# State-space stage: 32 unrolled token-major units instead of eight channel-major turns

## The edit

The stage becomes 32 units, one for each chunk of 128 tokens, written out without a loop. Outputs lie token-major: psY has tokens on its partitions and the 256 inner channels in its columns, so gate, mean square and output projection follow unit by unit. The carried state's part is one product of C with the undecayed state, and VectorE multiplies it by the decay per token. The skip D*x is a product with diag(D) that accumulates in psY. The decays that belong to a token or to a chunk come from three small products per sequence (decs). B and C are convolved together in one group of 128 partitions, straight from PSUM, and C is moved to the lower partitions by a DMA. R, E, M, Xdt, Xs and Btok have two buffers. The gated tile is transposed before the projection, and the inverse root is computed on ScalarE by Ln and Exp. On TensorE and VectorE the body of unit k stands ahead of the opening of unit k+1; the front of the sequence that is 5 steps ahead follows.

The diff, cut; the removed code of the engines is in the listing above.

```diff
-def sequence_turns(eng, turn):
-
-    turn(0, 0)
-    with eng.Fori(0, (BATCH - 2) // 2) as i:
-        turn(2 * i + 1, 1)
-        turn(2 * i + 2, 0)
-    turn(BATCH - 1, 1)
+GROUPS2 = 3
...
+        diagD = sb("diagD", [P, 2, P])
+        Xdt, Xs = sb("Xdt", [P, 2, SHEADS, HD]), sb("Xs", [P, 2, SHEADS, HD])
+        R, E, M = (sb(n, [P, 2, SHEADS, P]) for n in ("R", "E", "M"))
+        psE, psX, psG, psS, psY, psT = (pb(n, [P, 512]) for n in ("psE", "psX", "psG", "psS", "psY", "psT"))
...
+        UNITS2, FRONT = BATCH * TILES, 5
+        steps = range(-FRONT, UNITS2 + 1)
+        is_unit, is_seq = (lambda k: 0 <= k < UNITS2), (lambda b: 0 <= b < BATCH)
+        BC, X0, X1 = 0, 1, 2
+        SIL_BC, SIL_X1, SIL_Z23, SIL_X0, SIL_Z01 = 1, 2, 3, 4, 5
+        silus = lambda b, which: 5 * b + which
+        states = lambda k: (TILES - 1) * (k // TILES) + min(k % TILES + 1, TILES - 1)
...
+            def transpose_input(b):
+                at_least(pe, S.silu, silus(b - 1, SIL_Z23))
+                for j in range(TILES):
+                    last = pe.transpose(psA[:, 0, tok(j)], xn_tok[:, b * TILES + j, :], con["ident"])
+                last.then_inc(S.xt, 1)
+            def front(b, f):
+                if f == 0:
+                    pe.wait_ge(S.xT, b + 1)
+                    at_least(pe, S.silu, silus(b - 1, SIL_Z01))
                     for j in range(TILES):
...
+                        last = pe.matmul(psA[:, 1, j * SHEADS:(j + 1) * SHEADS], xT[:, tok(j)], win[:, WC - SHEADS:WC],
+                                         start=True, stop=True, skip_group_check=True)
                     last.then_inc(S.dtp, 1)
...
+                    pe.matmul(psA[:, 0, :], win[:, 2 * INNER:2 * INNER + P], xT[:, :], start=True, stop=True).then_inc(S.pBC, 1)
+                if f == 1:
+                    pe.wait_ge(S.a, b + 1)
+                    pe.wait_ge(S.u, b + 1)
+                    for i, sums in enumerate((tri, strict, con["ones"])):
+                        last = pe.matmul(psA[:, 1, i * 16:(i + 1) * 16], sums[:, 0:P], a[:, b, :, :], start=True, stop=True,
+                                         skip_group_check=True)
+                    last.then_inc(S.cum, 1)
+                    pe.wait_ge(S.conv, 3 * b + 1)
+                    pe.matmul(psA[:, 0, :], win[:, INNER + P:2 * INNER], xT[:, :], start=True, stop=True).then_inc(S.px1, 1)
+                if f == 2:
+                    pe.wait_ge(S.dec, b + 1)
+                    pe.matmul(psA[:, 1, :], win[:, INNER:INNER + P], xT[:, :], start=True, stop=True).then_inc(S.px0, 1)
+                    pe.wait_ge(S.conv, 3 * b + 2)
+                    project_z(b, 0, 2, S.pz23)
+                if f == 3:
+                    pe.wait_ge(S.conv, 3 * b + 3)
+                    project_z(b, 1, 0, S.pz01)
+            def project_z(b, bank, first, sem):
+                for i in range(2):
+                    last = pe.matmul(psA[:, bank, i * INNER:(i + 1) * INNER], xT[:, tok(first + i)], win[:, 0:INNER],
+                                     start=True, stop=True, skip_group_check=True)
+                last.then_inc(sem, 1)
+            def open_unit(k):
+                b, c = divmod(k, TILES)
+                q, t = b % 2, tok(c)
+                pe.wait_ge(S.R, k + 1)
+                at_least(pe, S.E, k)
+                pe.matmul(psE[:, :], strict[:, :], R[:, k % 2, :, :], start=True, stop=True).then_inc(S.seg, 1)
+                pe.wait_ge(S.silu, silus(b, SIL_X0))
+                at_least(pe, S.Xdt, k)
+                at_least(pe, S.Btok, k)
+                for h in range(2):
+                    pe.transpose(psX[:, h * P:(h + 1) * P], xc[:, q, X0 + h, t], con["ident"])
+                pe.transpose(psX[:, 2 * P:2 * P + SSTATE], xc[0:SSTATE, q, BC, t], con["ident"][0:64, 0:64]).then_inc(S.xtok, 1)
+                pe.wait_ge(S.C, 16 * (b + 1))
+                at_least(pe, S.Gm, k)
+                pe.matmul(psG[:, 0:P], xc[0:SSTATE, q, BC, t], Cs[:, q, t], start=True, stop=True,
+                          skip_group_check=True).then_inc(S.G, 1)
+            def body(k):
+                b, c = divmod(k, TILES)
+                q, t = b % 2, tok(c)
+                if c < TILES - 1:
+                    pe.wait_ge(S.Xs, k + 1)
+                    pe.wait_ge(S.Btok, k + 1)
+                    at_least(pe, S.state, states(k - 1))
+                    pe.matmul(psS[0:SSTATE, 0:INNER], Btok[:, k % 2, :], Xs[:, k % 2, :, :], start=True, stop=True,
+                              skip_group_check=True).then_inc(S.St, 1)
+                at_least(pe, S.y, k)
+                if c:
+                    pe.wait_ge(S.state, states(k - 1))
+                    pe.matmul(psY[:, INNER:2 * INNER], Cs[:, q, t], state[:, (c - 1) % 2, :, :], start=True, stop=True,
+                              skip_group_check=True)
+                pe.wait_ge(S.Xdt, k + 1)
+                pe.wait_ge(S.M, k + 1)
+                for r in range(2):
+                    pe.matmul(psY[:, r * P:(r + 1) * P], xc[:, q, X0 + r, t], diagD[:, r, :], start=True, stop=False,
+                              skip_group_check=True)
+                    for h in (2 * r, 2 * r + 1):
+                        last = pe.matmul(psY[:, h * HD:(h + 1) * HD], M[:, k % 2, h, :], Xdt[:, k % 2, h, :], start=False,
+                                         stop=True, skip_group_check=True)
+                last.then_inc(S.Y, 1)
+            def transpose_gated(k):
+                pe.wait_ge(S.yg, k + 1)
+                at_least(pe, S.ytok, k)
+                for h in range(2):
+                    last = pe.transpose(psT[:, h * P:(h + 1) * P], yg[:, k % 2, h * P:(h + 1) * P], con["ident"])
+                last.then_inc(S.yt, 1)
+            def project_out(k):
+                pe.wait_ge(S.yT, k + 1)
+                for h in range(2):
+                    last = pe.matmul(psT[:, 2 * P:3 * P], ygT[:, h, :], wout[:, h, :], start=h == 0, stop=h == 1, skip_group_check=True)
                 last.then_inc(S.out, 1)
...
+            for k in steps:
+                s, f = divmod(k + FRONT, TILES)
+                if is_unit(k):
+                    body(k)
+                if is_unit(k - 1):
+                    transpose_gated(k - 1)
+                if f == 0 and is_seq(s):
+                    transpose_input(s)
+                if is_unit(k + 1):
+                    open_unit(k + 1)
+                if is_seq(s):
+                    front(s, f)
+                if is_unit(k - 1):
+                    project_out(k - 1)
         @block.scalar
         def _(act):
@@ -1407,190 +1411,207 @@
                 act.add_instruction(mybir.InstLoadActFuncSet(name=nc.get_next_instruction_name(), act_func_set_id=LN_EXP_SET,
                                                              engine=mybir.EngineType.Activation, ins=[], outs=[]))
...
+            def inverse_root(k):
+                act.wait_ge(S.yg, k + 1)
+                step(act, act.activation(junk[:, :], yg[:, k % 2, :], ACT.Square, accum_out=ssq[:, k:k + 1]), S.sq, k + 1)
+                step(act, act.activation(lrs[:, k:k + 1], ssq[:, k:k + 1], ACT.Ln, bias=eps[:, :], scale=1.0 / INNER), S.rl, k + 1)
+                act.activation(rs[:, k:k + 1], lrs[:, k:k + 1], ACT.Exp, scale=-0.5).then_inc(S.rs, 1)
+            def decay(k):
+                act.wait_ge(S.seg, k + 1)
+                at_least(act, S.M, k - 1)
+                act.activation(E[:, k % 2, :, :], psE[:, :].rearrange("p (h i) -> p h i", h=SHEADS), ACT.Exp).then_inc(S.E, 1)
+            def copy_B(k):
+                act.wait_ge(S.Xdt, k + 1)
+                at_least(act, S.St, states(k - 2))
+                act.copy(Btok[:, k % 2, :], psX[:, 2 * P:2 * P + SSTATE]).then_inc(S.Btok, 1)
...
+            def decays(b):
+                act.wait_ge(S.cum, b + 1)
+                act.activation(decs[:, b, :, :, :].rearrange("p i j h -> p (i j h)"), psA[:, 1, 0:48], ACT.Exp).then_inc(S.dec, 1)
...
+            for k in steps:
+                s, f = divmod(k + FRONT, TILES)
+                if is_unit(k + 1):
+                    decay(k + 1)
+                if f == 0 and is_seq(s):
+                    copy_input(s)
+                if is_unit(k - 1):
+                    copy_gated(k - 1)
+                if is_unit(k + 1):
+                    copy_B(k + 1)
+                if is_unit(k - 1):
+                    inverse_root(k - 1)
+                if f == 0 and is_seq(s):
+                    softplus(s)
+                if f == 1 and is_seq(s):
+                    decays(s)
+                if f == 3 and is_seq(s):
+                    gates(s)
...
+            def masked_steps(k):
+                b, c = divmod(k, TILES)
+                pool.wait_ge(S.a, b + 1)
+                at_least(pool, S.seg, k - 1)
+                pool.tensor_tensor(R[:, k % 2, :, :], spread(tri[:, :], 1, SHEADS), spread(a[:, b, c, :], 2, P), ALU.mult).then_inc(S.R, 1)
+            def decayed_state(k):
```

(144 more changed lines are left out.)

226 lines of the change are left out of this document (53 added, 173 removed).

## The program it belongs to

```python
D_MODEL, D_STATE, D_CONV, HEADDIM = 128, 64, 4, 64
D_INNER, NHEADS = 256, 4
zxbcdt = X @ W_in.T
z, xBC, dt = split(zxbcdt)                 # 256, 256 + 2 * 64, 4 columns
dt = softplus(dt + dt_bias)
xBC = silu(causal_depthwise_conv(xBC, conv_w) + conv_b)
x, Bm, Cm = split(xBC)                     # 256, 64, 64
dA = exp(dt * -exp(A_log))
for t in tokens:
    h = h * dA_t + dt_t * Bm_t * x_t       # state of (head, 64, 64)
    y_t = h @ C_t
y = y + D * x
y = y * silu(z)
y = y * rsqrt(mean(y * y) + EPS) * norm_w
return y @ W_out.T
```

## Baseline

| quantity | value |
| --- | --- |
| median of 3 runs | 1949.55 us (1949.24 to 1954.4) |
| the profiled execution's own time | 1944.3 us |
| its span in the profile | 1942.5 us |
| granted TensorE clock, mean of the span | 0.838 of full speed |
| TensorE (PE) busy | 1453.4 us, 75% of the span |
| TensorE weight loads (PEld) busy | 908.2 us, 47% |
| VectorE (DVE) busy | 1225.1 us, 63% |
| ScalarE (ACT) busy | 986.3 us, 51% |
| GpSimd (POOL) busy | 719.6 us, 37% |
| instructions in the span | 31340 |

### Its profile

The page is one execution under the profiler, slowest core; times in us unless marked ns, Lnnn a source line. Parts: engine busy times, 40 slices in busy tenths (PEclk is TensorE's granted clock), DMA queues, the critical chain, the costliest instruction groups (busy, mean ns, idle before and its releaser), DMA issues. The chain is left out here.

```text
span 1942.5 us, 31340 instructions
## 1 busy us (share of the span) xinstructions
PE 1453.4 (75%) x9931; PEld 908.2 (47%) x9931; DVE 1225.1 (63%) x3171; ACT 986.3 (51%) x2106; POOL 719.6 (37%) x738
## 2 busy tenths in 40 slices
PE   3378787288999999999999985348888888750785
PEld 1144444155666666666665554114334433340674
DVE  5788884777777777777777773455555555351564
ACT  4655553466766776666777763343223332150442
POOL 1377775433333333333333330222221122145365
PEclk9666867599999999999999997667878777655897
DMA  1000000111111111111111010430000000002320
GB/s 50 1 1 1 1 1 24 69 26 27 25 26 26 26 26 23 24 26 26 26 26 25 21 23 12 142 94 6 6 1 5 5 0 0 0 1 79 88 59 15
DMA packets 45000, 51.76 MB, mean 27 GB/s; under 512 B 21025, under 2 KB 32163, under 8 KB 44722
## 3 DMA queue, kind: packets, MB, share of 16 engines
q1 hardware_dynamic: 42066, 43.53, 8.6%
q0 software_dynamic: 2784, 6.35, 1.0%
HBM read 17.15 MB, written 11.97 MB: 15 GB/s over the span
## 5 line engine op out<-in xcount | busy, mean ns | idle before, releaser
L938 ACT ACTIVATE a_prob<-a_psS,a_nmax,a_rc 128x128 f32<-128x128 f32 x512 | 192.2, 456 | 123.4 <-DVE a_nmax L1095 121.1
L1023 POOL TENSOR_TENSOR a_qr<-a_cq,a_sq_rot 128x512 f32<-128x512 f32 x64 | 81.5, 1273 | 336.2 <-DVE a_sq_rot L1070 336.2
L773 PE MATMUL a_psA<-s_wqkv,a_hT 128*128 128x512 f32 x384 | 187.9, 627 | 18.0 <-issue 16.6
L1093 DVE TENSOR_REDUCE a_mraw<-a_psS 128x4 f32<-128x512 f32 x128 | 87.8, 686 | 101.3 <-PE a_psS L791 99.6
L1471 POOL TENSOR_TENSOR s_Cdec<-s_dec,s_xc 64x512 f32<-64x512 f32 x32 | 42.4, 1324 | 220.6 <-ACT s_dec L1439 220.6
L427 POOL TENSOR_TENSOR s_root<-s_ss,con_sb 128x4 f32<-128x4 f32 x104 | 104.7, 1007 | 31.4 <-DVE s_ss L384 27.7
L773 PEld LDWEIGHTS a_psA<-s_wqkv,a_hT 128*128 128x128 f32 x384 | 70.5, 197 | 95.9 <-issue 94.1
L520 PE MATMUL s_psY<-s_hC,con_sb 128*128 128x320 f32 x208 | 112.7, 648 | 0.0
L1026 POOL TENSOR_TENSOR a_ck<-a_ck,a_sk_rot 128x512 f32<-128x512 f32 x64 | 81.7, 1276 | 75.5 <-DVE a_sk_rot L1070 75.5
L836 PE MATMUL a_psA<-a_v_skew,a_probT 128*64 128x65 f32 x1024 | 85.2, 226 | 30.6 <-issue 25.5
L867 PE MATMUL a_psT<-a_fnT,s_up 128*128 128x512 f32 x192 | 97.9, 634 | 12.3 <-issue 8.3
(11 more groups left out here) (277 smaller groups left out, 3971.8 us busy)
## 6 DMA issues: line engine op xcount, KB each, us to landing
a_v_skew<-a_v SPq DMA_DIRECT2D x112, 130.0 KB, 2.4
by_expert<-s_pad SPq DMA_DIRECT2D x1, 5050.5 KB, 29.1
e_blk<-by_expert SPq DMA_DIRECT2D x39, 129.5 KB, 2.2
s_wts<-ew SPq DMA_DIRECT2D x8, 515.0 KB, 7.7
a_ft<-y_tok SPq DMA_DIRECT2D x16, 128.0 KB
s_xin<-xn_tok SPq DMA_DIRECT2D x8, 256.0 KB, 2.3
a_ft<-y_tok SPq DMA_DIRECT2D x16, 127.0 KB
s_wqkv<-wqkv SPq DMA_DIRECT2D x1, 1536.0 KB, 8.3
```

Of the source, the lines that this page charges most:

```text
L773: pe.matmul(psA[:, i, :], h, w["wqkv"][:, layer(n), i, :], start=True, stop=True).then_inc(sem, 1)
L938: last = act.activation(prob[:, r, p, :], psS[:, r, p * P:(p + 1) * P], ACT.Exp, bias=nmax[:, r, p:p + 1], scale=rc[:, k % 4, h:h + 1])
L1093: step(dve, dve.tensor_reduce(mraw[:, r, :], psS[:, r, :].rearrange("p (h c) -> p h c", h=PAIRS), AX.X, ALU.max, negate=True), S.mraw, 2 * ...
```

## Forecast, written ahead of the run

TensorE, the fullest engine, was taken to bound the state-space stage: 343 - 81 + 16 = 278 us busy plus 35 idle gives 313 in place of 420, so 1949.5 - 107, about 1843 us; range 1798 to 1893 in 8 of 10 cases.

## On the chip

Faster: a run takes 8.7% less time than it did.

The changed kernel takes 1783.24 us (median of 3 runs, 1776.49 to 1783.38), where the kernel before took 1949.55 us. The ratio of the means is 0.9129, with a 95% interval of 0.909 to 0.9168 (that of the medians is 0.9147). The profiled execution has a span of 1781.6 us.

What follows compares the result with a forecast made beforehand.

Steps and rivals of the forecast that it cites:

- 81 removed: State-space stage, TensorE: broadcast sums (49.1 us) and state products (49.5) go, 24 products (17.8) come; about 81 us less.
- 16 added: State-space stage, TensorE: skip, transposed gated tiles and cumulative sums, less the dropped mean-square products, add 16 us.
- 278 us left: State-space stage: TensorE's busy time after the change, 343 - 81 + 16 = 278 us.
- 35 us of idle time: State-space stage: most of TensorE's 77 us of gaps close; 35 us of idle remain, fill and drain included.
- M of the next unit was to be ready in time: State-space stage: M of k+1 is ready before TensorE has finished the front of the next sequence, so most gaps close.
- 278 + 35 = 313 us: State-space stage: TensorE's busy time plus idle time gives 313 us in place of 420, 107 us less.
- a clock that stays at its upper level as the way to 1800 us: TensorE: if gaps are short enough for the clock to stay at its upper level, down to about 1800 us.
- the forecast's stage of 420 us: State-space stage before the change: 420 us, with TensorE busy 342.9 us and the other 77 us gaps.
- VectorE was forecast at 180 to 210 us: State-space stage: VectorE drops one of four convolutions, gains the joins, stays near 180 to 210 us, not the bound.
- The rival that each unit's chain of body, join, opening and M binds: Per-unit loop, 10 handovers: binds in place of the gaps; about 50 us of gain lost, near 1893 us; no separate chance.
- The rival of a slower kernel at 1962 us: VectorE's join, closing and opening: unit takes 13.5 us rather than 9, stage 432, about 1962 us; slower has chance 0.04.
- two brakes: State-space stage, slower case: GpSimd slows VectorE and ScalarE's block of gates stands in the way; neither sized alone.

## Afterwards

### Why the prediction was wrong

The direction was right and the size was not: a gain of 107 us was forecast and 166 us were measured. The main cause of the measured outcome is that two neighbouring units now overlap: the opening of unit k+1 runs beside the body of unit k, on TensorE, VectorE and ScalarE. With each opening put directly ahead of its own body the kernel took 1871.5 us, so the overlap is worth 88 of the 166 us. It pays twice. It closes the gaps of TensorE (41 us), and because the gaps are gone the granted clock stays at its upper level for most of the stage (47 us). The second half was left out of the forecast's sum.

The 154.3 us by which the stage shrank divide as follows. The middle row is the changed kernel with each unit's opening directly ahead of its own body, so that it has the same products and no overlap.

| kernel | stage, us | TensorE busy | TensorE idle | granted clock |
| --- | --- | --- | --- | --- |
| before | 423.5 | 349.8 | 73.7 | 0.77 |
| changed, no overlap | 357.0 | 281.6 | 75.4 | 0.76 |
| changed | 269.2 | 234.9 | 34.3 | 0.89 |

- Other and fewer products: 68 us (349.8 - 281.6, at nearly the same clock). The forecast had 65 us, 81 removed (the broadcast sums and the state's part) and 16 added, and 278 us left; 281.6 us were measured. This sum was right, but in part by luck. The 16 us for the skip, the transposed gated tiles and the cumulative sums, less the mean-square products, were too few: by their lines in the kernel without overlap they take 35.2 + 15.9 + 12.8 - 16.0 = 48 us. What made up for it was in no term: the products inside the chunk fell from 56.5 to 44.7 us, and the lines overlap more in time, adding up to 340 us for 281.6 us busy where they were 383 us for 349.8.
- Closed gaps: 39 us (73.7 - 34.3). The forecast kept 35 us of idle time, and 34.3 us are left. The size was right, its reason only in part: M of the next unit was to be ready in time, but TensorE waited for it 15 times, 14.4 us in all.
- The clock: 47 us (281.6 - 234.9, same products). This is the step that failed. The sum "278 + 35 = 313 us" priced the remaining products with durations of the kernel before, a mixture of both clock levels (0.77 on the mean). The changed stage ran at 0.89, and its busy time was 235 us, not 278. The forecast did name a clock that stays at its upper level as the way to 1800 us, but put it outside the likeliest case; it closed the gaps in one term and kept the clock that came with the gaps in the other.

The clock accounts for most of the miss and not for all. In the stage 107 us less were forecast and 154 us measured. Of the 47 us between them 43 are busy time (278 against 235), 1 is idle time, and 3.5 come from the forecast's stage of 420 us, which left out a little of the real one, 423.5 us. Another 12 us of the 166 lie outside the stage's windows: it starts 4.7 us earlier, 1.9 us are behind it, and 5.4 us are the difference between medians and profiled executions. With the busy time priced at 0.89, 278 x 0.77 / 0.89 = 241 us, the forecast would have been about 1805 us, an estimate from these two clocks.

That the clock comes back without the overlap, once the gap is filled, was tested by itself. In the kernel without overlap TensorE waited 3.6 us for M, VectorE's masked decays, in the last unit of six of the eight sequences. Twelve products of 128x128 that compute nothing, put into that gap, raised the clock from 0.76 to 0.89 and took about 36 us off that kernel, from 1871.5 to 1835.6 us, although TensorE had 23.6 us more to do. Without these its busy time was 237.5 us, near the 234.9 us of the changed kernel, so the overlap acts on the busy time almost only through the clock. In the kernel before, the same in its two long gaps gave 0.83 for 0.77, and 1936.4 us for 1946.9; the long gaps went, but one of up to 2.4 us came up in their place. Idle products shorten a gap and add activity at once, and no run tells which of the two the clock answers to. The Trainium skill, "TensorE: Matmul & The Clock Gate", section "What's actually happening", says of the clock that "the default state is throttled, and activity releases the throttle", and these runs agree: 0.76 against 0.89 with the same useful work.

It follows that a piece of TensorE work has no fixed price here. With the broadcast products (49.1 us by the profile) taken out of the kernel before, the time did not fall but rose from 1946.9 to 1958.1 us: TensorE's idle time grew from 73.7 to 96.2 us, at the places where they had stood, and the clock went down from 0.77 to 0.69. With them put back into the changed kernel, 35.4 us of products cost 5 us, hardly more than the runs can tell, with the idle time down from 34.3 to 18.7 us and the clock up from 0.89 to 0.96. So the 68 us above are what all the changes to the products were worth together, between two kernels whose clock and idle time happened to be equal. They are not a sum of prices of single products, and how much the broadcast sums contributed stays open.

The other steps: VectorE was forecast at 180 to 210 us in the stage and had 193.1; TensorE waits 14.4 us for its M, so it bounds a small part. The rival that each unit's chain of body, join, opening and M binds, at 1893 us, did not come: no wait of TensorE for M is longer than 1.5 us. The rival of a slower kernel at 1962 us named two brakes that are in the trace. GpSimd does slow VectorE (M 1214 ns for 687), and ScalarE's block of gates holds the opening up by 19.9 us in all in a kernel with the opening ahead of the body. Neither was priced alone; together they stayed far from the 1962 us.

The order in the description, body ahead of the next opening, is not what makes the gain: with the two swapped the kernel took 1788.4 us, which the intervals can't tell from 1783.2.

### What to carry to other kernels

When a change closes the gaps of a TensorE whose granted clock lies between its levels, price the work that remains at the clock it will have without the gaps, not by the rows of before: here that was 47 us of 154. Write down every product that the change touches, those that only get narrower too: here an undersized term and a missing one nearly cancelled. Look at where the waits are and how long they are, and not at the busy share alone: the kernel without overlap and with idle products was busy 81% of its stage at a clock of 0.89, while the kernel before was busy 83% at 0.77, with longest waits in the steady part of 1.5 us and 3.4 us. Short waits seem to cost clock too, though that was not tested alone: when the added products had taken the place of those of up to 1.5 us in the changed kernel, the clock went from 0.89 to 0.96. Before cutting products from an engine that waits several times per sequence, close its waits first: cut from the kernel before, which had waits of 3.4 us, 49.1 us of products brought nothing.

### What the runs showed of the hardware

Idle products of TensorE can shorten a kernel: 96 products of 128x128, 23.6 us, took 36 us off the kernel without overlap. The other way round, 49.1 us of products taken out of the kernel before made it 11 us slower, which had not been expected.

Whether GpSimd slows VectorE depends on where VectorE's operands lie. In the changed kernel M, from two tiles in SBUF, took 0.69 us alone, 1.21 us with 0.66 us of GpSimd's work beside it, and 1.78 us with 1.26 us, R and the end of another product. With the opening ahead of the body, R fell inside a convolution that reads PSUM:

```profile
1436.94 2.32 DVE L1539 SCALAR_TENSOR_TENSOR s_acc<-s_psA,s_small,s_acc 128x511 f32<-128x511 f32 x3
1437.16 1.03 POOL L1491 TENSOR_TENSOR s_R<-s_tri,s_a 128x512 f32<-128x512 f32 x1
...
1440.29 0.69 DVE L1560 TENSOR_TENSOR s_M<-s_E,s_Gm 128x512 f32<-128x512 f32 x1
```

The three taps took 2.32 us there, which is what they take anywhere else (750 ns each), and M took 0.69 us. The Trainium skill, "SBUF — State Buffer", section "Who interferes with whom", states that a VectorE instruction with two SBUF inputs contends with a GpSimd instruction that reads SBUF, and that one with at most one SBUF input does not, outside VectorE's two-port modes. Both halves agree with these lines.
